# Wide attention: the parts of two output norms and of the next batch's norm at other steps of a turn

## The diff under test

Five of the six parts stand at other steps, and `norm` and `xn` now come before `y_scale`. No instruction is added or taken away.

```diff
@@ class Wide @@
-    NORMS = {(1, 5): "y_norm1", (2, 2): "y_scale", (2, 4): "y_norm2", (3, 0): "y_add", (3, 2): "norm", (3, 5): "xn"}
+    NORMS = {(1, 5): "y_norm1", (2, 3): "norm", (3, 2): "xn", (4, 0): "y_scale", (4, 4): "y_norm2", (5, 2): "y_add"}
```

## What the kernel has to compute

```python
x = x + _layernorm(_L1_attn_ref(_layernorm(x), Wq, Wk, Wv, Wo, gamma, beta))

# _L1_attn_ref, xn being the normalised x
q, k, v = (jnp.einsum('bsd,hde->bhse', xn, W) for W in (Wq, Wk, Wv))
scores = jnp.where(causal, jnp.einsum('bhse,bhte->bhst', q, k) / 8, -jnp.inf)
out = jnp.einsum('bhst,bhte->bhse', _softmax(scores), v)
y = xn + out.transpose(0, 2, 1, 3).reshape(B, S, 1024) @ Wo
return (y - mean(y)) * rsqrt(var(y) + 1e-3) * gamma + beta
```

## Where the time went without the edit

| what | value |
| --- | --- |
| median of 3 runs (lowest to highest) | 2342.39 us (2338.79 to 2342.66) |
| the profiled execution's own time; its span | 2334.81 us; 2333.1 us |
| busy over the span: PE, DVE, ACT, POOL | 84%, 73%, 45%, 28% |
| mean granted TensorE clock | 0.961 |
| a turn, 854 to 966 us: PE busy, DVE busy | 98.36 us, 86.26 us of 112 us |
| granted clock in that stretch | 1.00 |

### One profiled run, no edit

The page is one execution under the profiler, slowest core; times in us unless marked ns, Lnnn a source line. Parts: engine busy times, 40 slices in busy tenths (PEclk is TensorE's granted clock), DMA queues, the critical chain, the costliest instruction groups (busy, mean ns, idle before and its releaser), DMA issues. The chain is left out here.

```text
span 2333.1 us, 42162 instructions
## 1 busy us (share of the span) xinstructions
PE 1950.4 (84%) x12511; PEld 992.0 (43%) x12666; DVE 1704.4 (73%) x3962; ACT 1054.4 (45%) x1981; POOL 642.1 (28%) x1132
## 2 busy tenths in 40 slices
PE   4887878868589888989898888749998989979996
PEld 2444444436334444535453444412333333237774
DVE  5777777757577777686878787678888888735666
ACT  1555555645144343333433343216666666634442
POOL 1222222226145444554545454410000000000000
PEclk8999999979699999999999999979999999989998
DMA  2000000030122221222222222000000000000000
GB/s 55 20 11 12 11 12 11 11 76 19 41 67 60 52 69 49 60 54 58 63 55 54 54 68 55 15 9 11 11 11 10 10 10 10 1 1 5 9 9 14
DMA packets 91745, 71.85 MB, mean 31 GB/s; under 512 B 22240, under 2 KB 89440, under 8 KB 91616
## 3 DMA queue, kind: packets, MB, share of 16 engines
q1 hardware_dynamic: 91616, 70.25, 12.3%
HBM read 8.60 MB, written 2.10 MB: 5 GB/s over the span
## 5 line engine op out<-in xcount | busy, mean ns | idle before, releaser
L1617 ACT ACTIVATE wide_probs<-banks 128x512 f32<-128x512 f32 (+1 forms) x384 | 201.3, 526 | 334.0 <-PE banks L1738 330.4
L499 ACT ACTIVATE last_probs<-banks 128x512 f32<-128x512 f32 x512 | 282.8, 596 | 150.2 <-PE banks L662 117.5
L372 DVE TENSOR_REDUCE last_neg_max<-banks 128x2 f32<-128x1024 f32 x256 | 309.5, 1222 | 52.8 <-PE banks L568 48.0
L1443 DVE TENSOR_REDUCE wide_neg_max<-banks 128x1 f32<-128x128 f32 (+3 forms) x512 | 229.7, 470 | 67.9 <-PE banks L1639 65.9
L499 ACT ACTIVATE first_probs<-banks 128x512 f32<-128x512 f32 (+1 forms) x384 | 190.8, 524 | 185.5 <-PE banks L662 184.8
L372 DVE TENSOR_REDUCE first_neg_max<-banks 128x2 f32<-128x256 f32 (+3 forms) x256 | 203.6, 821 | 67.9 <-PE banks L572 65.7
L1458 DVE RECIPROCAL wide_inverse<-banks 128x128 f32<-128x128 f32 x256 | 241.4, 946 | 9.7 <-PE banks L1662 9.4
L1738 PE MATMUL banks<-wide_q,wide_k 128*128 128x512 bf16 (+2 forms) x1016 | 203.4, 303 | 6.9 <-DMA wide_q<-wide_max_t 4.2
L1651 PE MATMUL banks<-wide_probs,wide_v 128*64 128x512 f32 (+3 forms) x1024 | 181.2, 454 | 3.2 <-POOL wide_probs L1418 3.2
L662 PE MATMUL banks<-last_q_alone,last_qkt 128*128 128x512 bf16 x483 | 165.8, 385 | 19.2 <-ACT last_probs L499 9.0
L1738 PEld LDWEIGHTS banks<-wide_q,wide_k 128*128 128x128 bf16 x1024 | 79.8, 98 | 202.1 <-ACT wide_probs L1617 95.3
(11 more groups left out here) (276 smaller groups left out, 3586.3 us busy)
## 6 DMA issues: line engine op xcount, KB each, us to landing
wide_q<-wide_part_high SPq DMA_DIRECT2D x128, 128.0 KB, 2.4
wide_k<-wide_part_high SPq DMA_DIRECT2D x256, 64.0 KB, 2.0
wide_q<-wide_part_low SPq DMA_DIRECT2D x128, 64.0 KB, 2.0
wide_k<-wide_part_low SPq DMA_DIRECT2D x128, 64.0 KB, 2.0
first_q_alone<-first_qkt SPq DMA_DIRECT2D x28, 128.0 KB, 2.5
last_q_alone<-last_qkt SPq DMA_DIRECT2D x28, 128.0 KB, 2.6
first_q_alone<-first_max_t SPq DMA_DIRECT2D x128, 2.0 KB
wide_q<-wide_max_t SPq DMA_DIRECT2D x128, 2.0 KB
```

The source lines that it names most:

```text
L372: nc.vector.tensor_reduce(s.neg_max[:, g, c, 2 * half:2 * half + 2], PS[:, bank:bank + 2, 0:keys], AX.X, ALU.max, negate=True).then_inc(s. ...
L499: nc.scalar.activation(s.probs[:, n % KEPT * GH + j, 0:width], PS[:, ST + j % 2, 0:width], ACT.Exp, scale=scale).then_inc(s.exp_done.sem, 1)
L1443: nc.vector.tensor_reduce(s.neg_max[:, p, c, a:a + 1], PS[:, n % 2, 0:P * (c + 1)], AX.X, ALU.max, negate=True).then_inc(s.row_max.sem, 1)
L1617: nc.scalar.activation(s.probs[:, sub, 0:width], PS[:, ST + i % 2, 0:width], ACT.Exp, scale=scale).then_inc(s.exp_done.sem, 1)
```

## Measured

Change in run time: -0.65%.

| | before | changed |
| --- | --- | --- |
| first comparison, median of 4 and 4 executions | 2342.52 us (2338.79 to 2343.9) | 2326.9 us (2322.0 to 2327.4) |
| its ratio, 95% interval | | 0.9935 (0.9921 to 0.9949) |
| again, later, median of 18 and 9 | 2334.71 us (2328.35 to 2343.86) | 2325.39 us (2322.99 to 2328.48) |
| its ratio, 95% interval | | 0.9963 (0.9946 to 0.9979) |
| profiled execution: its time; its span | 2334.81 us; 2333.1 us | 2327.4 us; 2325.7 us |

The kernel is faster: by 15.6 us in the first comparison, by 9.3 us in the second, by 7.4 us between the spans of the first two profiles. The changed kernel comes out alike each time; the kernel before doesn't. In the traces the whole difference lies in the wide attention, 8.7 us between the means of two traces each.

A forecast was written before the change was run, and what follows sets the result against it. TensorE at full granted clock, waiting for VectorE, was taken to bound the wide attention; gaps of 3.5 instead of 4.5 us save 1.0 us a turn, about 7 us over seven turns: 2335 us, range 2328 to 2343 us.

The forecast's parts named there:

- What bounds the kernel: In the wide attention TensorE sets the pace at full granted clock, losing to the norms only gaps waiting for VectorE.
- The gaps that go: TensorE's waits in pairs 2 and 3 before: 0.80, 1.06, 0.89, 0.25 and 1.5 us, 4.5 us a turn.
- The gaps that come: Waits at the parts' new steps in the wide attention, priced at 3.5 us a turn.
- `norm` at step 3: `norm`, 2.1 us long, partly hidden in about 1.1 us of slack at step 3, costs 1.0 us a turn.
- `xn` and `y_norm2`: `xn` at step 2 costs 0.2 us; `y_norm2` at step 4, after that step's maximum, 0.3 us a turn.
- The saving of a turn: New gaps of 3.5 us against 4.5 us before: 1.0 us less a turn of the wide attention.
- The count of turns: Six full turns, and the first and last with about half each, make seven: about 7 us less.
- The way to the other side: Pair 4 step 0 `y_scale` 2.9 us, step 3 `norm` 2.1 us unhidden: 6.0 us a turn, 1.5 us more, 2353 us.

## Looking back

### Why the direction was right and the gain larger than predicted

The main cause: TensorE waits less for VectorE, and none of the waits that are left in its steady turns is followed by a fall of its clock, a dip. The wait shows in every turn: 109.5 us before, 108.4 us after. The clock shows in the traces: four dips in the fourteen turns of two traces before, 1.6 us each, none in fourteen turns of two traces after. That a longer gap brings more dips was tested apart: with `xn` put back so that TensorE waits 1.79 us before the k projection, one turn in seven dipped and the kernel took 2330.7 us; with the scalings of `xn` issued twice, which makes that wait 2.70 us, five in seven did and it took 2344.8 us, 14.0 us more, of which the gap itself is some 6 us.

**What bounds the kernel.** The prediction said that TensorE sets the pace at full granted clock. That is the step that failed. It was read from one turn, 854 to 966 us, where the clock is 1.00. Two other turns of the same trace have a pair 4 of 15.74 us where that one has 14.16 us, and the same gap of 2.45 us ahead of it; the clock falls to 0.50 right behind. The prediction had no term for it; the runs put it at 4.8 us in one trace of before, 1.6 us in another, and nothing in two traces of the changed kernel.

**The gaps that go.** Said: 4.5 us a turn in the kernel before, 1.5 us of it at a 2.45 us gap, since a pair without norms waits 0.95 us there. They went, all of them.

**The gaps that come.** Said 3.5 us, measured 3.6 us, with two terms off that cancel. `norm` at step 3 was put at 1.0 us and cost 1.63 us, since its last instruction waited for a GpSimd addition (1.12 us instead of 0.17 us). `xn` and `y_norm2` were put at 0.5 us together and cost nothing; `xn` no longer met such an addition and took 1.11 us instead of 2.05 us. `y_scale` (said 1.5, measured 1.37) and `y_add` (0.5, 0.59) were right.

**The saving of a turn.** Said 1.0 us, measured 1.1 us.

**The count of turns.** Said: six full turns, and half a saving each for the first and the last. Measured, six turns save some 1.1 us each, about 6.4 us together, and the first nothing that stands out. The last gives back: from its q projection in pair 0 to the output projection it takes 105.1 us instead of 103.8 us, in two traces of each kernel. Its waits for VectorE grow, the largest to 1.73 us:

```profile
1472.90 1.08 PE L1662 MATMUL banks<-wide_sums,ones 128*64 128x512 f32 x4 [1.73 <-DVE wide_inverse L1458]
```

That line was 0.80 us before. `y_scale` and `y_add` now fall late in this turn, where TensorE has fewer projections to fill the time; that reading of the program wasn't tested. Without any dip the change is thus worth about 5 us, somewhat less than the 7 us predicted.

**The rest, as far as it is known.** Between the traces it adds up. The wide attention took 8.7 us less in the mean of two traces each: 5 us by the waits, 3.2 us by the dips (4.8 and 1.6 us before, none after), and about 1 us by turns, in one trace of before alone, in which `norm` waits for GpSimd. That agrees with the 9.3 us of the second comparison, whose interval (5 to 13 us) would also hold the 7 us predicted.

The 15.6 us of the first comparison don't come out of this, and 5 to 8 us of them are where the kernel before happened to stand: its four executions took 2342.5 us in the median, 31 and 18 later ones 2337.5 and 2334.7 us, while the changed kernel took 2326.9 and 2325.4 us. The prediction subtracted from that high figure; its 7 us off the later medians would be 2328 to 2331 us, so most of the miss in time is this; whether chance or the chip stood behind the four isn't known. That those four executions had more dips fits but isn't shown. The mean clock of an execution can't show it: it goes with the time for the changed kernel as well, and mostly tells of stages that the change leaves alone.

**Which part did it.** This stays open. With `xn` alone moved, two steps into pair 4, the kernel took 11.0 us less; with the three parts of y alone moved, 9.0 us less. Either is about as much as the whole change brought. In their traces the wide attention is only 2.2 and 4.3 us shorter than the mean of before, with three and four dips, and 1.6 and 2.9 us are gained outside it, in stages whose code is the same. The undisturbed turn with `xn` alone moved, 107.9 us, is even shorter than the changed kernel's 108.4 us, but four turns lose 1.6 us by a `norm` that waits for GpSimd, and three of these 1.6 us more by a dip. With the parts of y moved the clock fell in four turns of seven, but TensorE then no longer met a wait of 1.20 us for `y_scale`: pair 4 took 15.9 to 16.2 us with and 15.75 us without a dip.

**The way to the other side** that was feared, `y_scale` and `norm` at their whole 2.9 and 2.1 us, did not come: 1.37 and 1.63 us.

The Trainium skill, "TensorE: Matmul & The Clock Gate", Part 1, says that the engine's clock is gated between 1.2 and 2.4 GHz by how busy it has lately been; the traces here agree as to the two levels, with 0.50 granted behind some of the gaps of 2.45 to 2.70 us and 1.00 in the turns between. The prediction could have named the 2.45 us gap as a risk; how often it would cost, only the traces tell.

### What to carry to other kernels

Price a wait of the bounding engine twice: the time itself, and what its clock does right after. Take the starting time from many executions: four of one kernel stood 5 to 8 us above the medians of later ones, as much as the change was to bring. Read every turn of a loop, not one: two lengths of the same step in one trace (14.16 and 15.74 us) name a cost that comes in some turns only. When side work is spread over the steps of a pipeline, put each part where the engine's slack comes before the next deadline, and keep a long one away from the hand-over that everything waits for: waits of 1.63 and 1.37 us some 20 us apart were followed by no dip in 14 turns, while one of 2.45 to 2.70 us was in 13 of 24.

### What the runs showed of the hardware

A tiny VectorE instruction can take as long as a GpSimd instruction beside it. In the changed kernel the addition of a constant to 4 values a partition took 1.12 us (the timeline of DVE, then of POOL):

```profile
889.32 1.12 DVE L119 TENSOR_SCALAR wide_front_var_eps<-wide_front_mean_var 128x4 f32<-128x4 f32 x1
```

```profile
888.61 1.80 POOL L1400 TENSOR_TENSOR wide_sums<-wide_probs 128x768 f32<-128x768 f32 x1
```

GpSimd's addition ends at 890.41 us, VectorE's instruction at 890.44 us. Alone it takes 0.17 us. The Trainium skill, "SBUF — State Buffer", section "Who interferes with whom", says that the two engines share a pair of ports, held for a whole instruction by whichever issued first, and names `tensor_scalar` among those that can take it. The traces agree where the starts lie apart: 1.12 us where GpSimd had started 0.71 us before, and, with the parts of y alone moved, 0.17 us where VectorE started at 902.00 us and GpSimd's addition at 902.17 us. In the kernel before the two start within 0.01 us of each other, and the same instruction takes 0.17 us in some turns and 1.82 us in others, 0.6 us a turn apart: in none of seven turns of one trace and three of seven of another.

A single wait of TensorE in a loop that is otherwise busy can be followed by half the clock, in some turns and not in others of the same code. Over all eight traces:

| waits of TensorE in a turn | turns with a dip |
| --- | --- |
| one of 2.45 to 2.70 us | 13 of 24 |
| one of 1.64 to 2.02 us before the k projection | 1 of 7 |
| 1.10 and 0.83 us within 2 us | 3 of 8 |
| none above 1.63 us (the changed kernel) | 0 of 14 |

What tells a turn with a dip from one without isn't shown. A dip costs 1.4 to 1.6 us when nothing else holds TensorE (3 us where it lasted twice as long), and 0.2 to 0.4 us when TensorE would have waited for VectorE anyway. Between the traces, the stages that no change touched differed by up to 5.6 us.
